# Carrying each edge's 128 features through the sort of a four-layer graph network

### What is the reference?

```python
x = _layernorm(x + gat(x, edge_index, ...))
x = _layernorm(x + gcn(x, src, dst, edge_weight, ...))
# third layer: every edge counts for its src and for its dst node
seg = jnp.concatenate([src, dst])
raw = (x @ w_n)[seg] + jnp.concatenate([edge_emb @ w_e] * 2) + b      # edge_emb = edge_attr_128, 25000 x 128
score = jax.nn.leaky_relu(raw, negative_slope=0.2)
ex = jnp.exp(score - segment_max(score, seg)[seg])
att = ex / segment_sum(ex, seg)[seg]
agg = segment_sum(att[:, None] * jnp.concatenate([edge_emb, edge_emb]), seg)
x = _layernorm(x + jnp.where((deg > 0)[:, None], gelu(agg), x))
x = _layernorm(x + gru(x, edge_index, edge_weight, ...))
```

### What was edited?

The scattered record grows from 4 words to 132: the 128 features, loaded from `edge_attr_128` into the staging buffer by one DMA a half, and the four words behind them. SyncE waits for the scatters of two halves before ahead of that load. The finishing passes' gathers and stores go. `side_pass` reads the last four words of each record, and the edge attention reads the features out of the record table. In the GRU pass one counter that two engines raised becomes two, one for each engine; the order of its work stays.

```diff
+RW = D + 4
-    g.rec = {k: g.dram(f"rec_{k}", [EP, 4]) for k in KEYS}
+    g.rec = {k: g.dram(f"rec_{k}", [EP, RW]) for k in KEYS}
-        rec_stage = sb("rec_stage", [SP_P, 2, UB, 4])
+        rec_stage = sb("rec_stage", [SP_P, 2, UB, RW])
+        attr_there = Halves(g, "sort_attr", 16)
+        attrs = edge_attr.rearrange("(b p) f -> p b f", p=SP_P)
...
                             sp.dma_start(
                                 row[:, par, k].rearrange("p b a -> p (b a)"),
                                 bcast(edges, SP_P)).then_inc(rows_there.c[par].sem, 16)
+                            sp.wait_ge(scattered[k][par].sem, it * (16 * UB) + scattered[k][par].base)
+                        gate(g, sp)
+                        attr_there.inc(sp.dma_start(rec_stage[:, par, :, 0:D],
+                                                    attrs[:, bass.ds(it * (2 * UB) + par * UB, UB), :]), par)
                         zeroed.two_back(sp, par, it)
...
-                    nc.vector.tensor_copy(rec_stage[:, par], rec[:, bass.ds(it * (2 * UB) + par * UB, UB), :])
+                    nc.vector.tensor_copy(rec_stage[:, par, :, D:RW], rec[:, bass.ds(it * (2 * UB) + par * UB, UB), :])
...
                     for par in range(2):
+                        attr_there.this(pool, par, it)
                         for k, key in enumerate(KEYS):
...
-        self.rows = g.dram(f"{name}_rows", [P, CH, D])
+        self.rows = g.rec[name].rearrange("(q c) k -> q c k", c=CH)[:, :, 0:D]
...
-                sp.dma_start(rec[:], s.rec.rearrange("(q c) k -> q c k", c=CH)).then_inc(loaded.sem, 16)
+                sp.dma_start(rec[:], s.rec.rearrange("(q c) k -> q c k", c=CH)[:, :, D:RW]).then_inc(loaded.sem, 16)
...
-class Prefetch:
...
-        for u in range(2):
-            c = tile.t * 2 + u
-            self.there.inc(pool.indirect_dma_start(
-                out=self.rows[:, tile.slot(4), u, :], out_offset=None, in_=self.edge_attr,
-                in_offset=bass.IndirectOffsetOnAxis(ap=self.side.edge_i[:, c:c + 1], axis=0)), tile, 16)
...
-        self.kept.inc(act.dma_start(self.side.rows[:, bass.ds(tile.t * 2, 2), :], self.rows[:, tile.slot(4)]),
-                      tile, 16)
...
-                pre.gather(pool, Tile(0, 0))
                 for t in range(TILES):
-                    if t + 1 < TILES:
-                        pre.gather(pool, Tile(0, t + 1))
                     ln.power(pool, Tile(0, t))
                     g.slots.enter(pool, bound, t, named)
```

More of the change, by code:

```diff
@@ L210, in constants_pass, with sort_pass @@
     made.up(8)
-def sort_pass(g, src, dst, weight):
+def sort_pass(g, src, dst, weight, edge_attr):
     nc = g.nc
@@ L262, in sort_pass @@
         hist_sb = sb("hist_sb", [HG, 2, 2, 2 * LO])
-        pad = sb("pad", [88, 2, 4])
+        pad = sb("pad", [88, 2, RW])
         h_ps = ps("h_ps", [HG, 2, 2 * LO])
@@ L308, in _ @@
                 for k in range(2):
-                    last = nc.vector.memset(pad[:, k, column[k]:column[k] + 1], float(PAD_KEY))
+                    last = nc.vector.memset(pad[:, k, D + column[k]:D + column[k] + 1], float(PAD_KEY))
                 last.then_inc(prep.sem, 1)
@@ L586, in _ @@
                         pool.wait_ge(scattered[k][par].sem, scattered[k][par].base + 16 * HB)
-        for h in (rows_there, rows_used, zeroed, pos_there, split_there, low_there, *spread):
+        for h in (rows_there, rows_used, zeroed, attr_there, pos_there, split_there, low_there, *spread):
             h.up(steps)
@@ L655, in __init__ @@
         self.other_i = sb(f"{name}_other_i", [P, CH], I32)
-        self.edge_i = sb(f"{name}_edge_i", [P, CH], I32)
         self.key_i = sb(f"{name}_key_i", [P, CH], I32)
@@ L696, in _ @@
                 ch.step(nc.vector.tensor_copy(s.other_i[:], rec[:, :, 0]))
-                ch.step(nc.vector.tensor_copy(s.edge_i[:], rec[:, :, 3]))
                 v.wait_ge(keyed.sem, keyed.base + 1)
@@ L1321, in store @@
         stored.inc(eng.dma_start(tile_of(table, tile), buf), tile, 16)
-class Prefetch:
[L1328 to L1336, removed]
-        for u in range(2):
-            c = tile.t * 2 + u
-            self.there.inc(pool.indirect_dma_start(
-                out=self.rows[:, tile.slot(4), u, :], out_offset=None, in_=self.edge_attr,
-                in_offset=bass.IndirectOffsetOnAxis(ap=self.side.edge_i[:, c:c + 1], axis=0)), tile, 16)
-    def keep(self, act, tile):
-        self.there.this(act, tile)
-        self.kept.inc(act.dma_start(self.side.rows[:, bass.ds(tile.t * 2, 2), :], self.rows[:, tile.slot(4)]),
-                      tile, 16)
-    def up(self):
-        for r in (self.there, self.kept):
-            r.up()
 def gat_project_pass(g, x):
@@ L1527, in gat_score_pass, with gat_finish_pass @@
         powered.up(1)
-def gat_finish_pass(g, x, side, edge_attr):
+def gat_finish_pass(g, x):
     nc = g.nc
@@ L1555, in gat_finish_pass @@
         ln = Norm(g, sb)
-        pre = Prefetch(g, sb, side, edge_attr)
         named = g.sem("slots_named", "pool_dma")
@@ L1640, in store_h @@
                     store(act, h_stored, tile, (g.hid_a, flat(h[:, tile.slot()])))
-                run_tiles(act, (2, copy_x), (-2, store_x1), (-4, store_h), (-2, lambda tile: pre.keep(act, tile)),
+                run_tiles(act, (2, copy_x), (-2, store_x1), (-4, store_h),
                           (-2, copy_x1), (-3, copy_h), (-1, scales), (1, exps))
-                for r in (x1_stored, h_stored, pre.kept):
+                for r in (x1_stored, h_stored):
                     r.all(act)
@@ L1696, in _ @@
                 pool.wait_ge(named.sem, named.base + 16 * TILES)
-        for r in (ln, pre, loaded, x1_stored, h_stored, turned, x_t_there, product, den_there, rden_there, mean_there,
+        for r in (ln, loaded, x1_stored, h_stored, turned, x_t_there, product, den_there, rden_there, mean_there,
                   t_there, exped, low_there, summed, turned1, y_t_there, product1, h_there):
@@ L1700, in gat_finish_pass, with gcn_finish_pass @@
         named.up(16 * TILES)
-def gcn_finish_pass(g, side, edge_attr, next_side):
+def gcn_finish_pass(g, next_side):
     nc = g.nc
@@ L1795, in _ @@
                 run_tiles(act, (2, copies), (-2, store_x2), (-3, store_scores),
-                          (-2, lambda tile: pre.keep(act, tile)), (-1, scales), (1, squash))
-                for r in (x2_stored, sc_stored, pre.kept):
+                          (-1, scales), (1, squash))
+                for r in (x2_stored, sc_stored):
                     r.all(act)
@@ L1836, in gcn_finish_pass @@
         keys.up(16)
-        for r in (ln, pre, loaded, x2_stored, sc_stored, turned, a_t_there, product, squashed, summed, dotted, scored):
+        for r in (ln, loaded, x2_stored, sc_stored, turned, a_t_there, product, squashed, summed, dotted, scored):
             r.up()
@@ L2322, in gru_pass @@
             "msgs_scaled", "a_turned", "a_summed", "i_product", "pre_there")]
-        r_prod, z_prod, n_prod, r_there, z_there, gated_there, new_there, diff_there, mixed_there, h_there, back, \
-            out_there = [Line(g, n, order) for n in (
+        r_prod, z_prod, n_prod, r_there, z_there, gated_there, new_there, diff_there, mixed_there, h_there, back = [Line(g, n, order) for n in (
                 "r_product", "z_product", "n_product", "r_there", "z_there", "gated_there", "new_there", "diff_there",
-                "mixed_there", "h_new_there", "back_there", "out_there")]
+                "mixed_there", "h_new_there", "back_there")]
+        copied_out, skipped = Line(g, "rows_copied_out", kept), Line(g, "skip_added", normed)
         stats_there, mv_there, var_there, out_scaled = [Line(g, n, normed) for n in (
@@ L2344, in row_buf_free, with out_there @@
                 out_stored.back(eng, item, NORMED)
+        def out_there(item):
+            return skipped if item.final else copied_out
         def state(item):
@@ L2404, in load_rows @@
                             before = rows_in_items[p - IN]
-                            (out_there if before.final else h_turned).this(sp, before)
+                            (skipped if before.final else h_turned).this(sp, before)
                         rows_there.inc(sp.dma_start(flat(residual(item)), rows_of(g.x3, item)), item)
@@ L2409, in load_rows @@
                         if before.final:
-                            out_there.this(sp, before)
+                            skipped.this(sp, before)
                         else:
@@ L2430, in keep_rows @@
                     if item is not None and not item.final:
-                        out_there.this(sp, item)
+                        copied_out.this(sp, item)
                         if not item.slot and item.t == TILES - 1:
@@ L2500, in backs @@
                     h_there.this(pe, item)
-                    out_there.back(pe, item, 2)
+                    if item.n >= 2:
+                        out_there(order[item.n - 2]).this(pe, order[item.n - 2])
```

(14 more changed lines are left out.)

### What does the profiler show before the change?

One profiled execution on the slowest core, in us unless ns is written; L12 is line 12 of the kernel. 1 busy time (PEld: TensorE's weight loads), 2 busy tenths in 40 slices (PEclk: granted clock), 3 DMA queues, 4 the chain that ended last, 5 costly groups with the idle time before them and its releaser, 6 DMA issues. The chain is left out here.

```text
span 9013.8 us, 103898 instructions
## 1 busy us (share of the span) xinstructions
PE 4996.8 (55%) x19115; PEld 3416.6 (38%) x19115; DVE 4954.5 (55%) x18195; ACT 2964.6 (33%) x6054; POOL 5082.6 (56%) x5084
## 2 busy tenths in 40 slices
PE   6545551009666444444433843830089988888664
PEld 5444440006566333333433532520045544433332
DVE  3756661004577221224557337359967777878755
ACT  3022220001355101113420100148856655555422
POOL 0035554767677776776776556555566632221577
PEclk9977775555677555555555555555599999999887
DMA  7133342222588111117741231235556654454322
GB/s 212 37 120 116 116 116 89 53 54 78 135 202 197 29 22 20 22 27 194 164 112 43 70 105 44 69 122 191 187 180 204 201 172 159 158 158 140 116 74 63
DMA packets 773325, 1030.43 MB, mean 114 GB/s; under 512 B 214814, under 2 KB 417523, under 8 KB 772294
## 3 DMA queue, kind: packets, MB, share of 16 engines
q1 hardware_dynamic: 549558, 766.04, 26.9%
q0 software_dynamic: 138560, 158.70, 9.8%
q10 hardware_dynamic: 84944, 103.00, 3.6%
HBM read 567.39 MB, written 472.53 MB: 115 GB/s over the span
## 5 line engine op out<-in xcount | busy, mean ns | idle before, releaser
L1012 PE MATMUL pass_sum_ps<-pass_sums,pass_carry 1*128 1x129 f32 (+2 forms) x1960 | 739.8, 479 | 47.7 <-ACT pass_sums L1028 47.7
L999 PE MATMUL pass_sum_ps<-pass_scaled,pass_same 128*128 128x136 f32 (+1 forms) x784 | 278.4, 474 | 870.9 <-DVE pass_carry L983 697.8
L1028 ACT COPY pass_sums<-pass_sum_ps 128x129 f32<-128x129 f32 (+2 forms) x980 | 241.4, 246 | 1561.6 <-PE pass_sum_ps L1012 1535.7
L999 PE MATMUL pass_sum_ps<-pass_rowbuf,pass_same 128*128 128x129 f32 (+1 forms) x1176 | 420.2, 475 | 430.0 <-DMA pass_rowbuf<-hid_a,pass_stage_gather 286.4
L2487 PE MATMUL pass_gate_ps<-pass_node_h,w_hid 128*128 128x512 f32 x1176 | 613.6, 648 | 42.2 <-ACT pass_new L2520 42.2
L481 PE MATMUL pass_look_ps<-pass_hist_sb,pass_oh_t 98*125 98x256 f32 x1600 | 444.9, 427 | 342.3 <-DVE pass_junk_lo L525 341.9
L1298 ACT ACTIVATE pass_x_sb<-pass_y,pass_ln_shift,pass_ln_rstd 128x128 f32<-128x128 f32 x1176 | 482.5, 480 | 443.6 <-POOL pass_ln_shift L1290 437.7
L2708 POOL DMA_INDIRECT pass_msgs<-h,slot_ref x392 | 406.6, 1037 | 321.7 <-PE pass_turn_ps L1245 165.1
L1012 PEld LDWEIGHTS pass_sum_ps<-pass_sums,pass_carry 1*128 1x128 f32 x1960 | 487.6, 308 | 242.5 <-issue 118.8
L579 POOL DMA_INDIRECT rec_dst<-pass_rec_stage,pass_place x200 | 238.6, 1193 | 588.0 <-issue 316.0
L934 POOL DMA_INDIRECT agg_dst<-pass_sums,pass_stage_scatter x392 | 409.7, 1045 | 267.7 <-issue 138.3
(11 more groups left out here) (285 smaller groups left out, 15305.2 us busy)
## 6 DMA issues: line engine op xcount, KB each, us to landing
h<-pass_rows_out SPq DMA_DIRECT2D x294, 256.0 KB
pass_agg<-agg_dst SPq DMA_DIRECT2D x196, 272.0 KB
pass_xin<-in_x_dram SPq DMA_DIRECT2D x196, 256.0 KB
x<-pass_x_sb ACTq DMA_DIRECT2D x196, 256.0 KB
pass_xin<-x SPq DMA_DIRECT2D x196, 256.0 KB
pass_rows_in<-x SPq DMA_DIRECT2D x196, 256.0 KB
h_turned<-pass_node_new SPq DMA_DIRECT2D x196, 256.0 KB
pass_node_h<-h_turned SPq DMA_DIRECT2D x196, 256.0 KB
```

The costliest lines, as they stand in the source:

```text
L999: nc.tensor.matmul(sum_ps[:, u, 0:wide], same[:, half, u, :], scaled[:, half, u, 0:wide], start=True, stop=False)
L1012: ins = nc.tensor.matmul(sum_ps[:, u, 0:wide], carry[0:1, half, u, :], prev, start=False, stop=True)
L1028: ins = nc.scalar.copy(sums[:, half, u, 0:wide], sum_ps[:, u, 0:wide])
```

### How fast was the old version?

| what | value |
|---|---|
| median of 3 runs | 9023.05 us (9011.87 to 9029.77) |
| the profiled execution: its time, its span | 9015.5 us, 9013.8 us |
| busy over the span: PE, DVE, ACT, POOL | 4996.8, 4954.5, 2964.6, 5082.6 us |
| sort, 700 to 1300 us: VectorE idle until the row load of src lands | 223.3 us |
| sorted records of src: load issued, first use | 1450.66 us, 1453.86 us |
| GAT finishing pass: first and last gather of features | 2341.2 us, 2933.9 us |
| GCN finishing pass: first and last gather of features | 4053.1 us, 4635.2 us |
| software queue q0: packets, MB, share of 16 engines | 138560, 158.70, 9.8% |
| hardware queue q1: packets, MB, share of 16 engines | 549558, 766.04, 26.9% |

### What was expected?

SyncE was taken to bound the sort's placing loop and GpSimd to pace the finishing passes, with VectorE next. Sort +220, side loads +95, finishing passes -130 and -215 on 9023 gave 8993 us; predicted 8990, range 8820 to 9220.

### Faster or slower?

New time over old: 1.0101, so slower.

The change makes the kernel slower: 9110.05 us median (9101.36 to 9122.64, 4 runs) against 9019.77 us for the kernel before (9011.87 to 9029.77, 4 runs on the same chips), a ratio of 1.0101 with a 95% interval of 1.0083 to 1.0118. The prediction was 8990 us, in a range of 8820 to 9220: the time lies in the range, but the forecast was of a gain and the change loses 90 us.

What follows compares the result with a forecast made beforehand.

Steps and rivals of the forecast that it cites:

- The sort, predicted +220: Sort's placing loop: SyncE waits for the scatter of two halves ago, so 20 halves take 220 us longer.
- a period P with a wait of 61 - P: Sort's placing loop: rows land after 3 us, places 27 later, scatter ends 31 after; SyncE waits 61 - P, P about 54.
- 46 us of issues: Sort's placing loop: the time SyncE needs in each half to issue its transfers after its wait, 46 us.
- 2 us on the period for busier engines: Sort's placing loop: busier DMA engines add perhaps 2 us to the period of about 54 us.
- The loads of 16-byte pieces, predicted +95: Side loads: 128 runs become 25,088 pieces of 16 bytes each, twice, in the open; +95 us for both.
- a span of 20 to 60: Side loads: the time per packet in ns over 16 engines, taken from queue means.
- The finishing passes, predicted -345: Both finishing passes: without GpSimd's two gathers a tile they gain 130 and 215 us over 98 tiles.
- the claim that VectorE would be next, with a little slack: Finishing passes: without gathers VectorE sets the pace, 4.3 and 3.3 us a tile, with some slack 4.6 and 3.9.
- The 6.05 us a tile: GCN finishing pass before the change: the tile time assumed, with GpSimd's gathers nearly 3 us of it.
- the 2.15 us a tile that were to be gained: GCN finishing pass: the tile falls from 6.05 to 3.9 us, -215 us over 98 tiles.
- The later reads of the features in 512-byte pieces: Later loads of the rows in 512-byte pieces: they hide behind VectorE and TensorE, with no term in the sum.

### Why was the prediction wrong?

The main cause of the slowdown is the sort. It grew by 252 us, from 973 to 1224, while both finishing passes together gained 172 us; the smaller terms add 27. The sort's placing loop runs in 20 halves of ten blocks of edges. It was paced by SyncE's queue, which issued row loads and zero fills back to back, one half every 45.2 us, and the change put two things into that queue: a wait for the scatters of two halves ago, and a load of 640 KB. The wait added alone to the kernel before cost 162 us (1134 us of sort, 9172.4 us in all, ratio 1.0179). The load alone cost 133 us, the 528-byte scatters alone 52, load and scatters without the wait 184. All three together cost 252 and not 346: the longer the half, the less is left to wait for. SyncE stood still for 246 of 600 us with the wait alone and for 201 in the changed kernel.

**The sort, predicted +220, measured +252.** That SyncE was the bound, and that it would wait for scatters which start only when VectorE has named the places, was right. The model was a period P with a wait of 61 - P and then 46 us of issues, so P = (61 + 46) / 2 = 53.5. With the wait alone added to the kernel before, the half was 53.9 us in the mean. But the parts were others: SyncE stood still 22 us of such a half and not 7.5, and issued in 32 us and not 46, as its first five fills after a standstill took 3.73 us to issue instead of 13.77. What was issued before goes on moving while SyncE waits. What stood idle for about as long as the model said was the queue: its packets took 26.5% of the engines' time instead of the 32.0% of the full queue, which makes some 9 us of 53.9 (an estimate). What was mis-sized is the feature load inside the 46 us: it was counted at about 1 us, its own issue, with 2 us on the period for busier engines. With the load moved behind the fills, SyncE waited for nothing and the half was 55.5 us; the row load behind it took 9.56 us to issue where it had taken about 1. The same formula with 55.5 us of issues gives 58.2; the mean half of the changed kernel is 58.6. That the sum came near is partly luck of its form: the issues were short by some 10 us a half, and the formula passes on only half of such an error. The Trainium skill says on the page "DMA: Bandwidth & Descriptors", section "Anatomy of one DMA — SWDGE (gpsimd) path", that any semaphore wait happens on the issuing sequencer before dispatch; the trace agrees, with SyncE standing still for 128.7 and 72.6 us of 600 while the fills behind it waited for nothing themselves.

**The loads of 16-byte pieces, predicted +95, measured +27.** VectorE waited 16.7 and 16.5 us for the two instead of 3.0 each (the whole stretch with both grew by 21). The term took about 30 ns a packet out of a span of 20 to 60. The queues of the kernel before have means of 61 to 102 ns (share of the engines' time over packets), for packets of 1.1 to 1.4 KB, so no mean of a whole queue gives that span; 25,088 packets in 16.7 us on 16 engines are at most 10.7 ns each. The Trainium skill says in "DMA: Bandwidth & Descriptors", section "Specifications", that transfers below 512 bytes do not reach line rate; the trace agrees, as the same 0.40 MB moved at 24 GB/s in pieces of 16 bytes and at some 130 GB/s in 128 runs before (3.1 us from issue to use).

**The finishing passes, predicted -345, measured -172.** This is the step that turned the sign: with the sort and the loads as measured, 345 us of gain would still have made the kernel some 65 us faster. The gathers did set the pace, GpSimd was relieved, and the claim that VectorE would be next, with a little slack, failed. VectorE was busy 85% of a stretch of the GAT pass after the change and 68% in the GCN pass. The tile went from 5.99 to 5.14 us in the GAT pass (predicted 4.6) and from 5.58 to 4.69 in the GCN pass (predicted 3.9); in other profiles of the same code it was 4.86 to 5.01 and 4.34 to 4.41, still short of both. In the GCN pass TensorE waited 129.2 of 300 us for the load of the aggregate (before, 138.7, beside GpSimd's pace), and ScalarE 78.8 us for a store (before, for none). The next limit was the time that a transfer takes, set against the few buffers that are used in turn, a ring: a load for the tile three ahead is issued only when VectorE has freed the slot of the tile one back, one tile's time before TensorE needs it, and a store has one tile's time before its buffer of two is wanted again. With the aggregate loaded five tiles ahead the tile took 3.92 us, with the DMA share at 0.80 instead of 0.71, and with four store buffers besides 3.73: it was latency and not throughput. These are single executions, and moving the aggregate's load also freed TensorE from waiting for the x load. For the GAT pass, which waits for its aggregate in the same way (66.4 of 300 us), this was not tried.

**The GCN pass's pace before.** The 6.05 us a tile was not a tile's time: the pass begins with 40 us in which the key row is loaded and no tile is finished. From first sigmoid to last the tile took 5.58 us, so 0.47 of the 2.15 us a tile that were to be gained did not exist, 46 us over 98 tiles. VectorE's own work, 82.83 of 150 us, is 3.1 us of such a tile and not 3.3.

**What was right.** The later reads of the features in 512-byte pieces hid behind other work (+5.6 us over the whole edge attention, whose time with the old rows differed by 19 us between three kernels), and the GRU's split counter changed nothing (2443.0 and 2443.1 us).

**What stays open.** Why the load costs more than the scatters do, 133 us against 52 for a third of the added bytes, is only estimated. SyncE's transfers in the sort have 125 partitions, and their packets took 32.0% of the 16 DMA engines' time while the queue was full, mostly five of them under way at a time; they seem to run on five engines. On five, the load's 1,250 packets of 33 ns are 8.3 us a half, and 6.6 were measured. No kernel with another number of partitions was run. Issued by GpSimd the load cost 44 us less, but moved in larger packets too. Why the same code of the GCN finishing pass took 514 us in one profile and 480 to 486 in four others, and that of the GAT pass 523 against 496 to 510 in six, is not known.

### What carries over to other kernels?

SyncE computes nothing and can still set the pace through its queue: before a load or a wait is put into it, look at whether its timeline has a gap, and put what waits for late work behind what doesn't. When a bottleneck engine is relieved, the next limit need not be the next busiest engine; count how many tiles' time each load has between its issue and its use, since a ring that did not show while GpSimd set 5.6 us a tile was too short at 4.7. When a queue is full and the DMA engines are not, look at how many engines its transfers reach. Take a tile's time from first to last tile, not from the length of the pass.

### What did the runs show that I had not expected?

A DMA's price in a full queue is seen at the next one: the feature load issued in 0.61 us and the row load behind it in 9.56, though this queue's packets took only 30.4% of the 16 DMA engines' time. Five packets under way at a time and five packets of 4 bytes to each DMA suggest that its transfers, 125 partitions wide, used five engines. Moved to GpSimd's queue, the same load slowed five fills from 12.35 to 17.64 us in the halves shown. And 25,088 packets of 16 bytes landed in 16.7 us, 10.7 ns each, where the prediction had allowed 20 to 60.
